# Graph weights packed at 20 rows a head in three chunks, the value operand built by small copies, and x1 taken tile by tile

**Profiler page.** How to read it: one execution, slowest core, us unless ns; L and a number is a source line. 1 busy time by engine, 2 the same in 40 slices (tenths; PEclk the granted TensorE clock), 3 DMA queues, 4 the chain that set the end, 5 groups by cost and what they waited for, 6 DMA issues and landing times.

```text
span 432.0 us, 10515 instructions
## 1 busy us (share of the span) xinstructions
PE 416.3 (96%) x3682; PEld 371.1 (86%) x3682; DVE 333.5 (77%) x782; ACT 255.7 (59%) x505; POOL 157.0 (36%) x171
## 2 busy tenths in 40 slices
PE   7989999999999999999999999999999999999985
PEld 7867799879997899879997899879997898678975
DVE  1587468868988788868988788868988768868865
ACT  6347646664937566655937475656837574557433
POOL 5920335042443245043534245043524234035323
PEclk9959999999999999999999999999999999999998
DMA  7791630045001430054001520053000520110000
GB/s 261 252 311 45 177 76 2 3 125 129 27 5 52 128 74 25 2 147 104 24 2 50 137 65 25 2 164 85 24 2 26 164 61 3 28 56 2 24 2 24
DMA packets 19993, 31.46 MB, mean 73 GB/s; under 512 B 2288, under 2 KB 12288, under 8 KB 19712
## 3 DMA queue, kind: packets, MB, share of 16 engines
q1 hardware_dynamic: 19680, 30.60, 24.5%
q10 hardware_dynamic: 288, 0.52, 0.4%
HBM read 16.16 MB, written 2.11 MB: 42 GB/s over the span
## 4 chain that ended last, share of the span: by engine, by line
PE 79%; DVE 9%; DMA 3%; issue 3%; POOL 2%; ACT 2%; SPq 1%; DVEq 0%; ACTq 0%; POOLq 0%
PE bk L1384 15%; PE bk L1530 9%; PE bk L1478 7%; PE bk L1393 7%; PE bk L1561 7%; PE bk L1449 6%; PE bk L1645 5%; DVE mx L943 4%; PE bk L1630 3%; PE bk L1375 3%; PE bk L1637 3%; PE bk L1498 2%; PE bk L1577 2%; PE bk L1415 2%; PE bk L1462 2%
## 5 line engine op out<-in xcount | busy, mean ns | idle before, releaser
L943 DVE TENSOR_REDUCE mx<-bk 128x2 f32<-128x512 f32 x128 | 84.2, 684 | 8.9 <-PE bk L1449 8.4
L1449 PE MATMUL bk<-KS,QS 126*128 126x256 f32 x256 | 54.8, 302 | 2.0 <-DMA KS<-mask_scratch 1.1
L717 ACT ACTIVATE cw_f<-bk 128x512 f32<-128x512 f32 x64 | 36.4, 596 | 28.4 <-PE bk L1478 27.5
L1478 PE MATMUL bk<-QS,KS 128*128 128x256 f32 x256 | 52.0, 300 | 0.2 <-DMA QS<-mxp 0.2
L495 POOL TENSOR_TENSOR adj_i<-adj_i,edge 128x880 f32<-128x880 f32 x7 | 13.4, 1918 | 91.8 <-DVE cnt L969 91.8
L1478 PEld LDWEIGHTS bk<-QS,KS 128*128 128x128 f32 x256 | 37.3, 189 | 9.6 <-issue 5.9
L1449 PEld LDWEIGHTS bk<-KS,QS 126*128 126x128 f32 x256 | 40.1, 197 | 6.0 <-DVE mx L943 2.4
L717 ACT ACTIVATE PT_late<-bk 128x512 f32<-128x512 f32 x64 | 36.3, 596 | 7.3 <-PE bk L1478 6.4
L515 POOL TENSOR_TENSOR s<-s,mx 128x320 f32<-128x320 f32 x28 | 20.6, 735 | 53.1 <-DVE mx L1099 53.1
L1063 DVE COPY OT<-bk 128x256 f32<-128x256 f32 x32 | 13.5, 422 | 23.9 <-PE bk L1561 23.9
L475 POOL TENSOR_TENSOR hT_lo_part<-hT_lo_part_f,cw 128x512 fp32r<-128x512 f32 x14 | 17.7, 1287 | 27.7 <-DVE hT_lo_part L999 27.7
(11 more groups left out here) (250 smaller groups left out, 1172.2 us busy)
## 6 DMA issues: line engine op xcount, KB each, us to landing
QS<-qp SPq DMA_DIRECT2D x23, 256.0 KB, 3.9
KS<-kp SPq DMA_DIRECT2D x23, 256.0 KB, 3.7
adj_i<-in_adj SPq DMA_DIRECT2D x8, 440.0 KB, 3.3
xt<-in_x SPq DMA_DIRECT2D x8, 256.0 KB, 3.1
x<-in_x SPq DMA_DIRECT2D x8, 256.0 KB, 2.6
out<-acc SPq DMA_DIRECT2D x7, 256.0 KB, 2.2
ow_lo_f<-in_ow_w SPq DMA_DIRECT2D x1, 1280.0 KB, 10.6
gw<-in_gat_w SPq DMA_DIRECT2D x1, 1024.0 KB, 6.8
```

Source lines behind the costliest of these rows:

```text
L717: nc.scalar.activation(PT[n % PT_HEADS].rearrange("p t q -> p (t q)"), ST_BK[n % 2][:], ACT.Exp, scale=SCALE).then_inc(exp_done, 1)
L943: nc.vector.tensor_reduce(mx[:, t, n:n + 2], S_BK[j % 2][:].rearrange("p (h q) -> p h q", h=2), AX_X, ALU.max).then_inc(max_done, 1)
L1449: last = mm(S_BK[j % 2][:, i * L:(i + 1) * L], QS[0:SCORE_K, n + i, t * P:(t + 1) * P], KS[0:SCORE_K, n + i, :], start=True, stop=True)
L1478: last = mm(ST_BK[n % 2][:, t * L:(t + 1) * L], KS[:, n, t * P:(t + 1) * P], QS[:, n, :], start=True, stop=True)
```

**Starting point.**

| what | value |
| --- | --- |
| median of 3 runs | 433.37 us (432.9 to 433.53) |
| profiled execution's own time | 433.77 us |
| its span in the trace | 432.0 us |
| TensorE matmul busy | 416.3 us (96%) |
| TensorE weight load busy | 371.1 us (86%) |
| VectorE busy | 333.5 us (77%) |
| ScalarE busy | 255.7 us (59%) |
| GpSimd busy | 157.0 us (36%) |
| TensorE's share of the chain that ended last | 79% |

**Computes.**

```python
def layer0(x, cond, ...):                       # everything fp32
    n = adaln(layernorm(x), cond)
    x = x + softmax(q(n) @ k(n).T / 4, mask) @ v(n) @ wo.T + bo
    n = adaln(layernorm(x), cond)
    return x + gelu(n @ w1.T + b1) @ w2.T + b2

def graph(sf, cond_adj, label_bias, Wq, bq, Wk, bk, Wout, bout):   # for each of two directions
    kv = sf[:, :20]
    aff = einsum('bnhd,bmhd->bnhm', sf @ Wq.T + bq, kv @ Wk.T + bk) / 4
    w = softmax(where(cond_adj > 0, aff, NEG) + label_bias)        # b, 256, 16 heads, 20
    return einsum('bnhm,bmf->bnhf', w, kv) @ Wout per head + bout
    # kernel: kv @ Wout first, then w @ (that), with a column of ones for the softmax sum
```

**Change tried.** The graph weights are held at a pitch of 20 instead of 32 columns a head, so that six heads (120 rows) make a chunk and the 16 heads make three chunks (6, 6 and 4) instead of four. The value rows come from TensorE in four quarters of 32 partitions as before; VectorE copies them once to `v_rows`, and eight small DMAs a batch set them into the blocks of `VB`, which is zeroed once. Each head has 17 columns (16 and one for the sum). The output projection writes its token tiles to two banks with a semaphore each, and VectorE adds x1 and takes statistics tile by tile.

```diff
-NC = NH // CH
-KROW = P // CH
+CH = P // NONGT
+NC = -(-NH // CH)
+HEADS_OF = [range(c * CH, min(NH, (c + 1) * CH)) for c in range(NC)]
+QUARTERS = 4
+KROW = P // QUARTERS
 PT_HEADS = 8
-CV = CH * HD
-CW = CV + CH
+HW = HD + 1
 U = ND2 * NT
 
...
+            def value_blocks(b):
+                sp.wait_ge(v_rows_done, b + 1)
+                sp.wait_ge(o2_psum, U * b)
+                for j in range(CH):
+                    dst = VB[j * NONGT:(j + 1) * NONGT]
+                    if j < QUARTERS:
+                        sp.dma_start(dst[:, j::CH, 0:HD], v_rows[j * KROW:j * KROW + NONGT, 0:ND2 * NC]
+                                     ).then_inc(vb_in, 16)
+                    else:
+                        for d in range(ND2):
+                            q, first = (j - QUARTERS) * ND2 + d, d * NC * CH + j
+                            sp.dma_start(dst[:, first:first + CH + 1:CH, 0:HD],
+                                         v_rows[q * KROW:q * KROW + NONGT, ND2 * NC:]).then_inc(vb_in, 16)
+
...
-                nc.gpsimd.memset(s2[:], 0.0).then_inc(setup_pool, 1)
+                nc.gpsimd.memset(VB[:], 0.0).then_inc(setup_pool, 1)
                 pool.wait_ge(w_col, 16)
-                for d in range(ND2):
-                    for c in range(NC):
-                        nc.gpsimd.tensor_copy(VB[:, d, c, CV:CW], mask4).then_inc(setup_pool, 1)
+                pool.wait_ge(setup_pool, 6)
+                for e in range(ND2 * NC):
+                    nc.gpsimd.tensor_copy(VB[:, e * CH:(e + 1) * CH, HD], mask6).then_inc(setup_pool, 1)
...
                 def graph_weights(u):
                     act.wait_ge(p2T_psum, U * b + u + 1)
                     act.wait_ge(o2_psum, U * b)
-                    nc.scalar.activation(p2T[:, u].rearrange("p c q -> p (c q)"), bk[G_BK[u]][:],
+                    nc.scalar.activation(p2T[0:CH * NONGT, u].rearrange("p c q -> p (c q)"),
+                                         bk[G_BK[u]][0:CH * NONGT, 0:NC * P],
                                          ACT.Copy).then_inc(p2T_done, 1)
...
-                def graph_values():
+                def value_rows():
 
                     dve.wait_ge(vp_psum, b + 1)
-                    dve.wait_ge(o2_psum, U * b)
-                    nc.vector.tensor_tensor(
-                        VB[:, :, :, 0:CV].rearrange("p d c (j g) -> p (d c) j g", j=CH),
-                        values_bank[:, 0:P].rearrange("p (e o g) -> p e o g", o=1, g=HD)
-                        .to_broadcast([P, ND2 * NC, CH, HD]),
-                        mask4.rearrange("p (o j q) -> p o j q", o=1, q=1).to_broadcast([P, ND2 * NC, CH, HD]),
-                        ALU.mult).then_inc(vb_done, 1)
+                    dve.wait_ge(vb_in, 16 * 2 * QUARTERS * b)
+                    nc.vector.tensor_copy(v_rows[:].rearrange("p e g -> p (e g)"),
+                                          values_bank[:, 0:P]).then_inc(v_rows_done, 1)
 
                 def graph_scores(u):
                     d, t = divmod(u, NT)
@@ -1100,15 +1118,13 @@
 
...
                 heads_out(1)
                 if b is not None:
-                    graph_values()
                     if a is not None:
+                        value_rows()
                         edge_bias()
                     graph_scores(0)
                 heads_out(2)
...
+                    dve.wait_ge(xres_done, a + 1)
+                    dve.wait_ge(wo_first, a)
+                    nc.vector.tensor_tensor(x1[:, 0], bk[3][:, 0:D], x1[:, 0], ALU.add).then_inc(x1_first, 1)
+                    dve.wait_ge(x1_first, a)
+                    nc.vector.bn_stats(stats2[:, 0], x1[:, 0])
                     dve.wait_ge(wo_psum, a + 1)
-                    dve.wait_ge(xres_done, a + 1)
-                    nc.vector.tensor_tensor(x1[:].rearrange("p t d -> p (t d)"), bk[3][:],
-                                            x1[:].rearrange("p t d -> p (t d)"), ALU.add).then_inc(x1_done, 1)
+                    nc.vector.tensor_tensor(x1[:, 1], bk[2][:, D:2 * D], x1[:, 1], ALU.add).then_inc(x1_done, 1)
                     dve.wait_ge(x1_done, a + 1)
-                    norm_steps(a, x1, stats2, mv2, rstd2, ln2)
+                    nc.vector.bn_stats(stats2[:, 1], x1[:, 1]).then_inc(ln2, 1)
+                    moments(a, mv2, stats2, rstd2, ln2)
...
                 for k in range(ND):
                     nc.vector.tensor_scalar(kvT[:, k], FIN_SFT[0][:, k * P:k * P + KROW],
                                             col[:, C_BSELF + k:C_BSELF + k + 1], None, ALU.add).then_inc(kv_done, 1)
+                dve.wait_ge(vp_psum, b + 1)
+                nc.vector.tensor_copy(v_rows[:].rearrange("p e g -> p (e g)"), bk[4][:, 0:P]).then_inc(v_rows_done, 1)
                 features_low(0)
                 features_low(1)
                 dve.wait_ge(addb_step, 4 * b + 3)
@@ -1346,13 +1366,6 @@
                             mask8.rearrange("p (h o) -> p h o", o=1).to_broadcast([P, HPT, NONGT]),
                             ALU.add, ALU.mult).then_inc(kb_done, 1)
                 graph_scores(0)
-                dve.wait_ge(vp_psum, b + 1)
-                nc.vector.tensor_tensor(
-                    VB[:, :, :, 0:CV].rearrange("p d c (j g) -> p (d c) j g", j=CH),
-                    bk[4][:, 0:P].rearrange("p (e o g) -> p e o g", o=1, g=HD)
-                    .to_broadcast([P, ND2 * NC, CH, HD]),
-                    mask4.rearrange("p (o j q) -> p o j q", o=1, q=1).to_broadcast([P, ND2 * NC, CH, HD]),
-                    ALU.mult).then_inc(vb_done, 1)
                 graph_scores(1)
                 graph_scores(2)
                 graph_scores(3)
...
                 def graph_transpose(u):
                     pe.wait_ge(p2_done, U * b + u + 1)
-                    for c in range(NC):
-                        last = nc.tensor.transpose(bk[G_BK[u]][:, c * P:(c + 1) * P],
-                                                   s2[:, u, c * CH:(c + 1) * CH].rearrange("p h m -> p (h m)"), ident)
+                    for c, heads in enumerate(HEADS_OF):
+                        last = nc.tensor.transpose(bk[G_BK[u]][0:len(heads) * NONGT, c * P:(c + 1) * P],
+                                                   s2[:, u, heads.start:heads.stop].rearrange("p h m -> p (h m)"), ident)
                     last.then_inc(p2T_psum, 1)
 
                 def graph_values(u):
                     d = u // NT
                     pe.wait_ge(p2T_done, U * b + u + 1)
-                    for c in range(NC):
-                        last = mm(bk[G_BK[u]][:, c * CW:(c + 1) * CW], p2T[:, u, c], VB[:, d, c],
+                    if u == 0:
+                        pe.wait_ge(vb_in, 16 * 2 * QUARTERS * (b + 1))
+                    for c, heads in enumerate(HEADS_OF):
+                        rows = len(heads) * NONGT
+                        first = (d * NC + c) * CH
+                        last = mm(bk[G_BK[u]][:, heads.start * HW:heads.stop * HW], p2T[0:rows, u, c],
+                                  VB[0:rows, first:first + len(heads)].rearrange("p h w -> p (h w)"),
                                   start=True, stop=True)
                     last.then_inc(o2_psum, 1)
...
-                            for t in range(NT):
-                                last = token_product(bk[3], attnT, wo, t)
-                            last.then_inc(wo_psum, 1)
+                            token_product(bk[3], attnT, wo, 0).then_inc(wo_first, 1)
+                            token_product(bk[2], attnT, wo, 1).then_inc(wo_psum, 1)
...
                 graph_scores(3, ND2 * ND * b + ND + 1)
                 graph_transpose(1)
-                pe.wait_ge(vb_done, b + 1)
+                pe.wait_ge(vb_in, 16 * 2 * QUARTERS * (b + 1))
                 graph_values(0, b, bk[0])
                 graph_transpose(2)
```

More of the change, by code:

```diff
@@ L54 @@
 VW = 32
-CH = 4
-NC = NH // CH
-KROW = P // CH
+CH = P // NONGT
[3 more added lines that the diff above has]
+KROW = P // QUARTERS
 PT_HEADS = 8
-CV = CH * HD
-CW = CV + CH
+HW = HD + 1
 U = ND2 * NT
-C_BQ, C_BK, C_B1, C_ADA, C_GBQ, C_GBK, C_MASK8, C_MASK4, C_BSELF = 0, 2, 4, 12, 20, 24, 28, 36, 40
-C_IDENT = 42
+C_BQ, C_BK, C_B1, C_ADA, C_GBQ, C_GBK, C_MASK8, C_MASK6, C_BSELF = 0, 2, 4, 12, 20, 24, 28, 36, 42
+C_IDENT = 44
 NCOL = C_IDENT + P
@@ L133, in build @@
         mask8 = col[:, C_MASK8:C_MASK8 + HPT]
-        mask4 = col[:, C_MASK4:C_MASK4 + CH]
+        mask6 = col[:, C_MASK6:C_MASK6 + CH]
         ada_w = [cw[:, :, B + 2 * D * n:B + 2 * D * (n + 1)] for n in range(2)]
@@ L176, in build @@
         hT = cw_place.rearrange("p k c -> p (k c)")[:, 0:NM * L].rearrange("p (m q) -> p m q", m=NM), hT_lo_part
-        p2T = hT_f32.rearrange("p m q -> p (m q)").rearrange("p (u c q) -> p u c q", u=U, c=NC)
+        p2T = hT_f32.rearrange("p m q -> p (m q)")[:, 0:U * NC * P].rearrange("p (u c q) -> p u c q", u=U, c=NC)
         v = sb("v", [P, NT, D])
@@ L187, in build @@
         KB = sb("KB", [P, ND2, ND, HPT, NONGT])
```

(60 more changed lines are left out.)

**Outcome.** The kernel now needs 0.65% less time.

The changed kernel takes 430.59 us (median of 5 runs, 429.81 to 430.88), the kernel before, measured beside it, 433.49 us; the ratio is 0.9935 with a 95% interval of 0.9922 to 0.9948, so 2.8 us less. The profiled execution took 430.88 us, its span is 429.1 us.

The account below looks back on a forecast made before the run. It took VectorE's chain from x1 to the low parts as the bound, with shed TensorE work mostly becoming waiting: 433.37 - 0.9 (six middle steps) - 0.2 (step without a next batch), last batch about nothing, = 432.3 us; range 430.2 to 433.9.

Parts of the forecast that it names:

- Most of the shed TensorE work becomes waiting: Graph part: 1.28 us of TensorE work shed a step, 10.2 us over eight batches; nearly all expected to become waiting.
- The chain sheds its 0.17 us wait for ScalarE: VectorE's chain from x1 to the low parts loses this wait; six steps give 6 x 0.15 = 0.9 us.
- The x1 split gives little: Middle steps: after the key remainders, two additions and two statistics of about 0.4 us each end about where the old pair ended.
- Nothing else in the middle steps moves: Middle steps: the sum held only 6 x 0.15 = 0.9 us for them, with no further term.
- The drain gives 0.2 us: The step without a next batch gains perhaps 0.2 us.
- The last batch nets nothing: Last batch: operand build off the chain and shorter products gain about 0.85 us; copy before feature remainders loses about 0.9 us.
- The small copies have several microseconds in hand: The eight small copies of value rows were said to have several microseconds before they are needed.

**Why the prediction was right, and where not.**

The forecast was 432.3 us, 1.1 us less; measured were 430.59 us, 2.8 us less, inside the range and in the direction forecast, but the step was more than twice the one forecast. About 1.0 us of it comes from two shifts that no changed line explains (below); that part is luck.

**The main cause.** The packing takes 8 of 32 small products (transposes of the weights and value products) out of every batch, 8.3 us of TensorE's busy time in all, but in a middle step they stood in front of products that wait for VectorE. What shortened the steps by design is VectorE's chain from x1 to the MLP's low part, which the tile-by-tile x1 made 0.16 us shorter a step, and TensorE's shorter queue, which let that chain set the pace. With the x1 split undone the middle steps were 0.96 us longer and the kernel took 432.22 us; with the split alone they were 0.14 us shorter than before and the kernel took 432.4 us, against 433.2 us of the kernel before beside both. In these steps the split pays only where the packing has made TensorE's queue short; the packing alone leaves VectorE's longer chain as the bound. By the profiles, the 2.2 us of the middle steps are 0.96 for the split on top of the packing, about 0.6 for the packing alone, and 0.63 for a shift in GpSimd's timing.

**Most of the shed TensorE work becomes waiting: right.** 10.2 us were reckoned; the lines of these transposes and value products were busy 50.2 us before and 39.9 after, 10.3 less, and the middle steps gave back 2.22 us from all causes. The traces show the waits (0.25 and 0.30 us a step for VectorE), and four useless products put back in each of six steps, 2.8 us of work, lengthened the middle steps by 0.14 us, which is within the scatter of 0.15.

**The chain sheds its 0.17 us wait for ScalarE, 0.15 us a step or 0.9 us: the right mechanism, sized too large.** The wait is gone in the changed kernel. The packing without the split gave 288.87 - 287.61 = 1.26 us in the middle steps, of which 0.63 us has another cause (below), so about 0.6 us. One reason can be read in the traces: the two low parts take 1.46 us from start to end instead of 1.36. A GpSimd addition runs beside them in both kernels. Before, it began with the first low part, and the two low parts took 1.02 and 0.41 us and the addition 0.74; in the changed kernel it began 0.27 us after the first, and they took 0.58 and 0.95 us and the addition 0.92. The Trainium skill, "SBUF — State Buffer", section "SBUF: two separate sides", says that VectorE, when it has two SBUF inputs, and a GpSimd operation that reads SBUF exclude each other from a shared port pair for the whole instruction. Both traces agree with that, as the low part that outlasts the addition is the long one each time, but no run here took the overlap away.

**The x1 split gives little: this step failed.** I laid out two additions and two statistics of about 0.4 us each, one after another, and ended where the old pair had ended. In the trace they start at 246.15, 246.60, 246.94 and 247.38 us, and the first begins 0.08 us before the key remainders end: 1.66 us from the first start to the last end, on a chain that no longer waits the 0.23 us for the second tile's product. Undoing it cost 0.16 us a step, 0.96 us in six. This is the largest single term that the sum lacked.

**Nothing else in the middle steps moves: wrong by 0.63 us.** GpSimd's first low part of the hidden rows came 0.36 us sooner in the loop's first pass and 0.08 us sooner in the other four, though that stage is untouched. One idle instruction put into GpSimd's setup brought the old delays and 0.63 us back; two did not. This part of the gain is luck of placement, and the forecast had no term for it.

**The drain gives 0.2 us: measured 0.68.** 0.37 us of it is a gap in front of the second addition of the question row in the last batch, 0.43 us before and 0.06 after. It stood at 0.43 in the kernel before and with the split undone, and at 0.06 in all six kernels that have the split. The gap goes with the split, yet the split changes no line that runs in this stretch, which has its own code for x1. So it may be a matter of place in VectorE's stream, as with GpSimd above; no idle instruction on VectorE was tried, and the cause stays open. The two chains that ended last, kernel before, then changed, between TensorE's product and the addition (VectorE's queue, then time in which nothing seen in the profile was waited for):

```profile
412.67 0.02 DVEq L1258
412.69 0.43 issue
```

```profile
409.92 0.02 DVEq L1278
409.94 0.06 issue
```

The remaining 0.3 us is of the size forecast.

**The last batch nets nothing: nearly right.** Both terms measured as reckoned: 1.04 us lost by the copy ahead of the feature remainders (0.9 forecast), 0.81 us gained by the operand's build leaving the chain and by shorter products (0.85 forecast); net 0.23 us lost.

**The small copies have several microseconds in hand: wrong, without a price here.** Each holds the issuing queue for 0.77 us, so the eight, issued from 412.36 us on, ended at 418.86 us in the changed kernel, and the first value product came at 420.02. With the copy of the value rows moved behind the remainders, everything ahead of that product ran 1.0 us earlier and the product then waited 1.77 us for the last copy; 0.9 us were lost again, of which about 0.5 because one issue took 1.28 us. In the kernel with TensorE work put back, whose last batch is that of the changed kernel, the product's weight load already waited 0.32 us for the copies, without a loss in the time of the last batch: next to nothing was in hand.

**What to carry to other kernels.**

Taking work from the busiest engine is worth only the gap up to the next chain that ends at the same point, so find that chain first, and price a change that shortens both together; each half measured alone can look like nothing. Lay out a chain of small dependent operations by the distances between their starts, not by the sum of their lengths. Small DMAs cost their queue a fixed time each: count issue time times number before calling them early.

**What the runs showed of the hardware.**

- One more or one fewer instruction in the setup of an engine shifted an untouched stage almost 100 us later: GpSimd's start after a wait moved by 0.35 us in the loop's first pass and 0.08 us in the other four, at one idle instruction more and not at two. The cause is open. A gain or loss of 0.1% can be no more than this.
- Small copies inside SBUF held the issuing queue for 768 ns each at 2.5 KB and 774 ns at 7.5 KB (medians of 32 each). One issue in the last batch of one kernel took 1.28 us. There, the last issue ended at 419.32 us and the product that waited for the copies began at 420.46, so the last had landed at most 1.14 us after its issue ended.
- With the split undone, the clock in the drain (the step that takes in no new batch) fell to half. Busy times by stretch, in the order PE, PEld, DVE, ACT, POOL, then the granted clock; first that kernel, then the changed one:

```profile
388.00:392.00 4.00, 2.94 (x22) 2.18 (x21) 3.89 (x13) 2.03 (x5) 2.05 (x4) 1.00 0.12 25
392.00:394.00 2.00, 2.00 (x12) 1.76 (x12) 1.04 (x4) 2.00 (x6) 2.00 (x3) 0.63 0.00 0
394.00:396.00 2.00, 2.00 (x11) 2.00 (x11) 1.94 (x3) 1.98 (x3) 0.58 (x1) 0.51 0.00 0
```

```profile
388.00:392.00 4.00, 2.93 (x22) 2.18 (x20) 3.89 (x13) 2.03 (x5) 2.04 (x4) 1.00 0.10 29
...
394.00:396.00 2.00, 1.67 (x14) 1.48 (x14) 1.88 (x3) 1.98 (x4) 0.67 (x1) 1.00 0.00 0
```

TensorE had been equally idle in both, 2.94 and 2.93 of 4 us busy, and only one was granted 1.2 instead of 2.4 GHz; its first twelve hidden products took 2.32 us, in the kernel before 1.43. The two kernels with idle GpSimd instructions had the same drop there (0.56 and 0.50 from 392 to 394 us) and a drain about 1.0 us longer; the changed kernel, the one with work put back and the one with the later copy had none. The kernel before, 3.62 of 4 us busy from 390 us on, had no drop, nor had it with the split alone. The Trainium skill, "TensorE: Matmul & The Clock Gate", section "What's actually happening", says that the number of products run at the low clock at a kernel's start varies from run to run of one and the same kernel. At the start these profiles agree with that: the changed kernel and the one with the later copy are alike up to the last batch, and were granted 0.97 and 0.73 from 24 to 26 us. For the drop in the drain each kernel has one profile, and no run here shows whether it comes and goes in one and the same kernel. The three drops all fell in kernels with the packing, so the time that it frees on TensorE may carry a risk of about 0.9 us in some executions, and part of the distance between 432.22 and 430.59 us may be this.
